# Four extra bf16 matmuls of 448 columns per expert in the expert loop of a two-layer metaformer kernel

## The chip, the cores and the metric

The kernel runs on one core of one Trainium2 chip. The metric is the device time of one execution in microseconds (us), the median of three runs. The profile is one further execution, recorded by the hardware profiler.

## What is computed

The input is an image batch of 16 x 128 x 128 x 128 floats. Each of two layers adds a token mixer (a random-feature attention in layer 0, a depthwise convolution in layer 1) and then a feed-forward part with 64 experts. The change lies in the experts alone. Each expert takes its 8 best tokens of each of the 16 images, pools them, and puts the pooled row through two small matrix products with a GELU between them:

```python
logits = jnp.einsum('bsd,ed->bse', x, gate_w) + gate_b
probs = jax.nn.softmax(logits, axis=1)
vals, idx = jax.lax.top_k(probs.transpose(0, 2, 1), K)          # K = 8, E = 64 experts
...
pooled = jnp.einsum('bked,bke->bed', gathered, topv)
h = jnp.concatenate([pooled.transpose(1, 0, 2), ones], axis=-1)
h = jax.nn.gelu(jnp.einsum('ebd,edh->ebh', h, weight1), approximate=False)   # D = 128 -> H = 512
h = jnp.concatenate([h, ones], axis=-1)
out = jnp.einsum('ebh,eho->ebo', h, weight2)                    # H = 512 -> O = 128
...
outputs = outputs.at[jnp.arange(Bn)[:, None], flat_idx].add(weighted)
```

## The kernel before

```python
pe.wait_ge(w_in[r], 32 * (i + 1))
until(pe, biased, i, r + 1 - R)
```

`until` is a wait on a counter that belongs to a ring of four.

Of the kernel before, what the change touches and what calls it, by code (L numbers as in the profile page):

```python
# [5 lines left out]
BF16 = mybir.dt.bfloat16  # L6
# [11 lines left out]
T = 16  # L18
CH = T * 128
E, HID = 64, 512  # L20
R1 = C + 2
K_AMP = 6.0 ** 0.5
DN = CR ** -0.25
# [448 lines left out]
def settle(eng):  # L472

    eng.sem_inc(SETTLED[0], 1)  # L474
# [16 lines left out]
def until(eng, flow, i, n):  # L491

    eng.wait_ge(flow.sem, i * flow.per + (flow.per + n))  # L493
# [115 lines left out]
def tile_statistics(nc, g, s, t, rows):  # L609
    last = nc.vector.bn_stats(g.bn[:, s % 4, t, :], rows[:, t, 2:R1])  # L610
    if t == 3:
        last.then_inc(g.stats.sem, 1)
# [31 lines left out]
def gate_divide(nc, pool, g, k, i, s, rows):  # L644
# [4 lines left out]
    by = g.rn.rs[:, s % 2, :].rearrange("p (t a) -> p t a", a=1).broadcast_to([128, 4, E])  # L649
    nc.gpsimd.tensor_tensor(g.divided[:, (s // 2) % 2, :, s % 2, :], rows[:, :, R1:R1 + E], by, ALU.mult).then_inc(g.rn.dev.sem, 1)  # L650

# [94 lines left out]
def queries(nc, sem, p, k, nb, scratch):  # L746

    steps = 2 * nb
    with ExitStack() as scope:
# [6 lines left out]
        qt = sb("qa_qt", [128, 2, 512])  # L756
        x1 = sb("qa_x1", [128, 8, 4, R1 + E])
        rs = sb("qa_rs", [128, 4 * T])
# [31 lines left out]
        with nc.Block() as block:  # L790
            @block.sync
            def _(sp):
# [7 lines left out]
                def body(i, s, live):  # L800
# [10 lines left out]
                    if live(RO + ST):  # L811
# [5 lines left out]
                        sp.dma_start(sink[bass.ds(i2 // 2, 1), bass.ds(i2 % 2, 1), s2, :, :, :]  # L817
                                     .rearrange("b j x y d -> (b j x) y d"), x1[:, s2 % 8, :, 0:R1]).then_inc(stored[s2 % 8], 16)

# [54 lines left out]
            def _(act):  # L874
# [3 lines left out]
                def body(i, s, live):  # L878
# [13 lines left out]
                    if live(TU):  # L892
# [4 lines left out]
                        for e in range(2):  # L897
                            last = nc.scalar.copy(x1[:, s2 % 8, 2 * e:2 * e + 2, 2:R1 + E],  # L898
                                                  ps[:, 2 + 4 * e, 0:2 * (C + E)].rearrange("p (t d) -> p t d", t=2))
# [18 lines left out]
            def _(dve):  # L918
# [3 lines left out]
                def body(i, s, live):  # L922
# [10 lines left out]
                    if live(RO):  # L933
                        until(dve, x_out, i, s - RO + 1)
                        until(dve, inv, i, s - RO + 1)
                        for e in range(2):
                            for a in range(2):
                                row = x1[:, s2 % 8, 2 * e + a, 2:R1 + E]
                                last = nc.vector.scalar_tensor_tensor(row, ps[:, 4 + e, 193 * a:193 * a + 192],  # L939
# [73 lines left out]
def experts(nc, sem, p, k, nb, layer, rows):  # L1013

    tag = f"e{layer}_"
# [3 lines left out]
    with ExitStack() as scope:  # L1020
# [35 lines left out]
        ps = scope.enter_context(nc.psum_tensor(tag + "ps", [128, 8, 512], F32))  # L1056
# [3 lines left out]
        if layer == 0:  # L1060
            with nc.Block() as block:
                @block.vector
                def _(dve):
                    nc.vector.tensor_tensor(k.total[:, :], k.totals[:, 0, :], k.totals[:, 1, :], ALU.add)
# [146 lines left out]
        with ExitStack() as inner:  # L1211
            def sbi(name, shape, dt=F32):
                return inner.enter_context(nc.sbuf_tensor(tag + name, shape, dt))
            W1 = sbi("W1", [128, R, HID])
            W2 = sbi("W2", [128, R, 4, C])
            hb = sbi("hb", [128, R, 4, nb])
            hg = sbi("hg", [128, R, 4, nb])
            ob = sbi("ob", [nb, R, C])
            w_in = [sem(tag + f"w_in{r}") for r in range(R)]
            up, biased, active, down, moved = (Flow(sem(tag + n), R) for n in ("up", "biased", "active", "down", "moved"))  # L1220
            o_out = [sem(tag + f"o_out{r}") for r in range(R)]
            with nc.Block() as block:
                def expert_loop(eng, body):
                    for r in range(R):
                        body(0, r, True)
                    with eng.Fori(1, E // R) as i:
                        for r in range(R):
                            body(i, r, False)

                @block.sync  # L1230
                def _(sp):
                    def body(i, r, first):
                        until(sp, down, i, r + 1 - R)
                        settle(sp)
                        e = bass.ds(i, 1)
                        sp.dma_start(W1[:, r, :], p.weight1[layer].rearrange("(i r) d h -> i r d h", r=R)[e, r, 0:C, :]
                                     .rearrange("a d h -> (a d) h")).then_inc(w_in[r], 16)
                        sp.dma_start(W2[:, r, :, :], p.weight2[layer].rearrange("(i r) h o -> i r h o", r=R)[e, r, 0:HID, :]
                                     .rearrange("a (q p) o -> (a p) q o", p=128)).then_inc(w_in[r], 16)
                    expert_loop(sp, body)  # L1240

                @block.tensor
                def _(pe):
                    up.prime(pe)
                    down.prime(pe)

                    def second(i, r):
                        until(pe, active, i, r + 1)
                        until(pe, moved, i, r + 1 - R)
                        for q in range(4):  # L1250
                            last = nc.tensor.matmul(ps[0:nb, 4 + r, 0:C], hg[:, r, q, :], W2[:, r, q, :], start=q == 0, stop=q == 3)
                        last.then_inc(down.sem, 1)

                    def body(i, r, first):
                        pe.wait_ge(w_in[r], 32 * (i + 1))
                        until(pe, biased, i, r + 1 - R)
                        pooled_e = PT[:, :, :].rearrange("p (i r) b -> p i r b", r=R)[:, bass.ds(i, 1), r, :] \
                            .rearrange("p a b -> p (a b)")
                        for q in range(4):
                            last = nc.tensor.matmul(ps[:, r, nb * q:nb * q + nb], W1[:, r, 128 * q:128 * q + 128], pooled_e,  # L1260
                                                    start=True, stop=True)
                        last.then_inc(up.sem, 1)
                        if not (first and r == 0):
                            second(*((i, r - 1) if r else (i - 1, R - 1)))
                    expert_loop(pe, body)
                    second(E // R - 1, R - 1)

                @block.vector
                def _(dve):
                    biased.prime(dve)  # L1270
                    moved.prime(dve)

                    def out(i, r):
                        until(dve, down, i, r + 1)
                        if not (isinstance(i, int) and i == 0):
                            dve.wait_ge(o_out[r], 16 * i)
                        nc.vector.tensor_copy(ob[:, r, :], ps[0:nb, 4 + r, 0:C]).then_inc(moved.sem, 1)

                    def body(i, r, first):
                        until(dve, up, i, r + 1)  # L1280
                        until(dve, active, i, r + 1 - R)
                        bias = b1T[:, :, :].rearrange("p (i r) q -> p i r q", r=R)[:, bass.ds(i, 1), r, :] \
                            .rearrange("p a (q z) -> p (a q) z", z=1).broadcast_to([128, 4, nb])
                        nc.vector.tensor_tensor(hb[:, r, :, :], ps[:, r, 0:4 * nb].rearrange("p (q b) -> p q b", q=4), bias,
                                                ALU.add).then_inc(biased.sem, 1)
                        if not (first and r == 0):
                            out(*((i, r - 1) if r else (i - 1, R - 1)))
                    expert_loop(dve, body)
                    out(E // R - 1, R - 1)

                @block.scalar
                def _(act):
                    active.prime(act)

                    def store(i, r):
                        until(act, moved, i, r + 1)
                        e = bass.ds(i, 1)
                        act.dma_start(k.moe.rearrange("(i r) b o -> i r b o", r=R)[e, r, :, :].rearrange("a b o -> (a b) o"),
                                      ob[:, r, :]).then_inc(o_out[r], 16)

                    def body(i, r, first):
                        until(act, biased, i, r + 1)
                        until(act, down, i, r + 1 - R)
                        nc.scalar.activation(hg[:, r, :, :], hb[:, r, :, :], ACT.Gelu).then_inc(active.sem, 1)
                        if not (first and r < 2):
                            store(*((i, r - 2) if r >= 2 else (i - 1, R + r - 2)))
                    expert_loop(act, body)
                    store(E // R - 1, R - 2)
                    store(E // R - 1, R - 1)
                    for r in range(R):  # L1310
                        act.wait_ge(o_out[r], 16 * (E // R))
# [910 lines left out]
```

## Time and profile before

| | us |
|---|---|
| median of 3 runs | 9353.16 (9338.29 to 9358.85) |
| the profiled execution, its own time | 9358.66 |
| its span, first to last instruction | 9357.0 |
| PE busy over the span | 7658.5 (82%) |
| DVE busy over the span | 7191.4 (77%) |
| expert loop of layer 0 | 4809.7 to 5045 |
| expert loop of layer 1 | 8284.2 to 8520 |

PE is TensorE's matmul side and PEld its weight loads, which overlap. PEclk is the clock that was granted to TensorE, as a share of the full 2.4 GHz: it is granted at either 1.0 (2.4 GHz) or 0.5 (1.2 GHz), and a number between is a mean over time. Line numbers are those of the kernel before. In the changed kernel the lines of the loop stand some lines further down (1260 becomes 1267, 1251 becomes 1254).

### The profile page before, as it was taken

The page shows a single profiled execution, that of the slowest core. Times are in us where ns is not written, and L with a number is a line of the kernel's source. Part 1 is how long each engine was busy: PE and PEld are TensorE (multiplying, and loading weights), DVE is VectorE, ACT ScalarE, POOL GpSimd, SP SyncE. Part 2 cuts the span into 40 slices and gives each one's busy share as a digit, 9 for nine tenths or more (in the row PEclk, how much of TensorE's full clock was granted, in tenths as well). Part 3 has the DMA queues.
Part 4 walks back from the last instruction along what each step waited for, and adds up shares of the span by engine and source line. Part 5 has one row for each costly group of instructions (what it writes and reads, how often), then busy time and mean ns, then how long its engine had stood idle before and what let it go on. Part 6 is the DMA issues. An engine that isn't in the chain of part 4 may idle for free. (4 is left out here: it accounts for less than half of the span.)

```text
span 9357.0 us, 229420 instructions
## 1 busy us (share of the span) xinstructions
PE 7658.5 (82%) x63295; PEld 6897.5 (74%) x63295; DVE 7191.4 (77%) x21083; ACT 5119.9 (55%) x14354; POOL 6255.4 (67%) x9120
## 2 busy tenths in 40 slices
PE   7999999989899999989457588888888888277666
PEld 6888888888888888889446577777777777156444
DVE  7999999989889888989714688888888888525222
ACT  4666666678888888888400145555555555200222
POOL 5777777768787777878421578787787788312443
PEclk9999999999999999999756899999999999656666
DMA  2112112133333333333123356556565564232999
GB/s 86 72 72 76 72 72 75 64 89 107 98 106 102 98 107 101 104 105 102 51 85 91 118 152 173 148 161 166 144 165 165 146 173 126 56 99 75 365 402 384
DMA packets 1035522, 1204.81 MB, mean 129 GB/s; under 512 B 125968, under 2 KB 849552, under 8 KB 1001744
## 3 DMA queue, kind: packets, MB, share of 16 engines
q1 hardware_dynamic: 677776, 771.03, 27.6%
q10 hardware_dynamic: 307840, 274.24, 10.0%
q0 software_dynamic: 49152, 151.18, 4.2%
q8 instruction: 266, 4.36, 0.2%
q14 instruction: 488, 4.00, 0.1%
HBM read 777.92 MB, written 417.11 MB: 128 GB/s over the span
## 5 line engine op out<-in xcount | busy, mean ns | idle before, releaser
L1714 PE MATMUL ps_conv<-cv_parts,cv_band 128*128 128x127 f16 (+1 forms) x12288 | 1625.9, 232 | 252.2 <-DMA cv_band<-bands 131.2
L1714 PEld LDWEIGHTS ps_conv<-cv_parts,cv_band 128*128 128x128 bf16 x12288 | 1340.4, 149 | 416.0 <-issue 213.1
L1714 PE MATMUL ps_conv<-cv_signs,cv_band 128*128 128x127 f16 (+1 forms) x12288 | 1618.6, 231 | 0.0
L1714 PEld LDWEIGHTS ps_conv<-cv_signs,cv_band 128*128 128x128 f16 x12288 | 1315.6, 149 | 0.0
L1963 POOL TENSOR_TENSOR cv_norm<-cv_x,cv_mean 128x512 f32<-128x512 f32 x512 | 806.2, 1575 | 423.6 <-DVE cv_parts L1902 359.2
L1848 DVE SCALAR_TENSOR_TENSOR cv_x<-ps_conv,unscale,cv_x 128x128 f32<-128x128 f32 x2048 | 798.0, 458 | 336.1 <-PE ps_conv L1714 333.2
L848 PE MATMUL ps_queries<-ctx,qa_qt 128*128 (+1 forms) x4096 | 834.5, 349 | 205.4 <-ACT qa_qt L903 107.9
L848 PEld LDWEIGHTS ps_queries<-ctx,qa_qt 128*128 128x128 f32 x4096 | 682.1, 196 | 309.4 <-issue 145.4
L889 ACT ACTIVATE qa_qp<-qa_qb,qa_bias,qa_sc 128x128 f32<-128x128 f32 x2048 | 842.0, 491 | 1.3 <-POOL qa_bias L983 1.3
L248 PE MATMUL ps_keys<-wk,ka_x 128*128 128x192 f32 x4096 | 841.8, 328 | 0.0
L309 ACT ACTIVATE ka_kp<-ka_kb,ka_bias,ka_sc 128x128 f32<-128x128 f32 x2048 | 841.1, 484 | 0.0
L1763 ACT ACTIVATE cv_parts<-cv_norm 128x512 f16<-128x512 f32 x512 | 323.0, 631 | 866.1 <-POOL cv_norm L1965 830.3
L838 PE MATMUL ps_queries<-wq,qa_x 128*128 128x192 f32 x4096 | 753.5, 327 | 8.4 <-DMA qa_x<-in_x 5.2
L1965 POOL TENSOR_TENSOR cv_norm<-cv_norm,cv_rs 128x512 f32<-128x512 f32 x512 | 728.3, 1422 | 40.2
L954 DVE SCALAR_TENSOR_TENSOR qa_qb<-ps_queries,qa_rs,bq 128x192 f32<-128x192 f32 x2048 | 710.2, 410 | 56.7 <-PE ps_queries L838 49.4
L344 DVE SCALAR_TENSOR_TENSOR ka_kb<-ps_keys,ka_rs,bk 128x192 f32<-128x192 f32 x2048 | 746.0, 410 | 8.9 <-PE ps_keys L248 4.4
L259 PE MATMUL ps_keys<-ka_kp,ka_xt 128*128 128x129 f32 x4096 | 645.3, 281 | 104.2 <-ACT ka_kp L309 104.2
L939 DVE SCALAR_TENSOR_TENSOR qa_x<-ps_queries,qa_dinv,qa_x 128x192 f32<-128x192 f32 x2048 | 704.7, 407 | 0.1
L259 PEld LDWEIGHTS ps_keys<-ka_kp,ka_xt 128*128 128x128 f32 x4096 | 576.4, 192 | 140.4 <-issue 77.5
L838 PEld LDWEIGHTS ps_queries<-wq,qa_x 128*128 128x128 f32 x4096 | 655.9, 191 | 10.9 <-DMA qa_x<-in_x 5.5
L898 ACT COPY qa_x<-ps_queries 128x384 f32<-128x384 f32 x1024 | 439.9, 481 | 381.1 <-PE ps_queries L863 291.7
L248 PEld LDWEIGHTS ps_keys<-wk,ka_x 128*128 128x128 f32 x4096 | 643.6, 191 | 0.1
(296 smaller groups left out, 20664.9 us busy)
## 6 DMA issues: line engine op xcount, KB each, us to landing
cv_band<-bands SPq DMA_DIRECT2D x4096, 38.2 KB, 2.1
x_wide<-qa_x SPq DMA_DIRECT2D x512, 260.0 KB, 3.8
cv_x<-x_wide ACTq DMA_DIRECT2D x256, 520.0 KB, 4.1
ka_x<-in_x SPq DMA_DIRECT2D x128, 1024.0 KB, 4.6
qa_x<-in_x SPq DMA_DIRECT2D x128, 1024.0 KB, 6.7
x_rows<-cv_x ACTq DMA_DIRECT2D x256, 512.0 KB, 4.3
tc_x<-x_rows SPq DMA_DIRECT2D x512, 256.0 KB, 9.0
out<-tc_o POOLq DMA_DIRECT2D x512, 256.0 KB, 6.2
```

The costliest lines, as they stand in the source:

```text
L248: last = nc.tensor.matmul(ps[:, u % 4, 192 * e:192 * e + 192], x[:, s, 128 * t:128 * t + 128], k.wk[:, :], start=True, stop=True)
L259: last = nc.tensor.matmul(ps[:, 6 + s % 2, 0:129], xt[:, s, t, 0:128], kp[:, s % 2, t, :], start=t == 0, stop=t == T - 1)
L309: last = nc.scalar.activation(kp[:, s % 2, t, 0:128], kb[:, s, t, 64:192], ACT.Exp, bias=bias[:, s, t:t + 1], scale=sc[:, s, t:t + 1])
L344: last = v.scalar_tensor_tensor(kb[:, s, t, :], ps[:, u % 4, 192 * e:192 * e + 192], rs[:, s, t:t + 1], k.bk[:, :], ALU.mult, ALU.add)
L838: last = nc.tensor.matmul(ps[:, e, 192 * a:192 * a + 192], x[:, c, 128 * tt:128 * tt + 128], k.wq[:, :], start=True, stop=True)
L848: last = nc.tensor.matmul(ps[:, 4 + e, 193 * a:193 * a + 193], qt[:, s2 % 2, 128 * t:128 * t + 128], k.ctx[:, bass.ds(i2 // 2, 1), :].rear ...
L889: last = nc.scalar.activation(qp[:, s2 % 2, t, :], qb[:, s2 % 8, t, 64:192], ACT.Exp, bias=bias[:, h, tt:tt + 1], scale=sc[:, h, tt:tt + 1])
L954: last = nc.vector.scalar_tensor_tensor(qb[:, s % 8, t, :], ps[:, e, 192 * a:192 * a + 192], rs[:, tt:tt + 1], k.bq[:, :], ALU.mult, ALU.add)
L1714: last = nc.tensor.matmul(out[:, to], weights.bitcast(BF16) if kind == 0 else weights, moving, start=dy == 1 and step == 0, stop=dy == 2 a ...
L1848: last = v.scalar_tensor_tensor(X[:, q, :, 2 + c], ps[:, u % 4, 128 * n:128 * n + 128], k.unscale[:, c:c + 1], X[:, q, :, 2 + c], ALU.mult ...
L1963: gp.tensor_tensor(norm[:, u % 2, :, :], x, by_row[0], ALU.subtract).then_inc(made.sem, 1)
L1965: gp.tensor_tensor(norm[:, u % 2, :, :], norm[:, u % 2, :, :], by_row[1], ALU.mult).then_inc(made.sem, 1)
```

## The change

At the start of an expert, after its two waits, PE does four matmuls more. The stationary operand is 128 x 128 and the moving one 128 x 448 of a bf16 tile `steady` filled with 1.0; the result goes to columns 64 to 511 of PSUM bank r, which nothing reads. The tile is filled once per layer by DVE at the start of the block, and PE waits for that once. The four are there for each of the 64 experts of each layer, 512 in all. Nothing else is changed.

```diff
@@ -18,6 +18,7 @@
 T = 16
 CH = T * 128
 E, HID = 64, 512
+STEADY = 4
@@ -1216,6 +1217,8 @@
             hb = sbi("hb", [128, R, 4, nb])
             hg = sbi("hg", [128, R, 4, nb])
             ob = sbi("ob", [nb, R, C])
+            steady = sbi("steady", [128, 448], BF16)
+            steady_in = sem(tag + "steady_in")
@@ -1254,6 +1257,10 @@
                     def body(i, r, first):
                         pe.wait_ge(w_in[r], 32 * (i + 1))
                         until(pe, biased, i, r + 1 - R)
+                        if first and r == 0:
+                            pe.wait_ge(steady_in, 1)
+                        for _ in range(STEADY):
+                            nc.tensor.matmul(ps[:, r, 64:512], steady[:, 0:128], steady[:, :], start=True, stop=True)
@@ -1267,6 +1274,7 @@
                 @block.vector
                 def _(dve):
+                    nc.vector.memset(steady[:, :], 1.0).then_inc(steady_in, 1)
                     biased.prime(dve)
                     moved.prime(dve)
```

On PE, the start of the expert loop of layer 0 reads as follows before. A row is a line, an instruction, what it writes and reads (`e_PT` and `e_W` are the pooled rows and the weights, `e_hg` the activated rows), its shape, and how many follow one another:

```order
L1242 UNCONDITIONAL_BRANCH
L1260 MATMUL e_ps<-e_PT,e_W 128x16 x8
L1251 MATMUL e_ps<-e_W,e_hg 16x128 x4
L1260 MATMUL e_ps<-e_PT,e_W 128x16 x4
L1251 MATMUL e_ps<-e_W,e_hg 16x128 x4
```

The same place of the changed kernel:

```order
L1245 UNCONDITIONAL_BRANCH
L1263 MATMUL e_ps<-e_steady 128x448 x4
L1267 MATMUL e_ps<-e_PT,e_W 128x16 x4
L1263 MATMUL e_ps<-e_steady 128x448 x4
L1267 MATMUL e_ps<-e_PT,e_W 128x16 x4
L1254 MATMUL e_ps<-e_W,e_hg 16x128 x4
L1263 MATMUL e_ps<-e_steady 128x448 x4
L1267 MATMUL e_ps<-e_PT,e_W 128x16 x4
L1254 MATMUL e_ps<-e_W,e_hg 16x128 x4
```

Four matmuls of 448 columns now stand ahead of each first product, so they follow the second product of the expert before the last.

On DVE, the start of the same block in the changed kernel (before, the MEMSET isn't there):

```order
L1275 UNCONDITIONAL_BRANCH
L1277 MEMSET e_steady 128x448
L1292 TENSOR_TENSOR e_hb<-e_ps,e_b1T 128x64 x2
L1285 COPY e_ob<-e_ps 16x128
L1292 TENSOR_TENSOR e_hb<-e_ps,e_b1T 128x64
```

One instruction has been put ahead of the first bias; the rest of DVE's list is as it was.

## Rows read from the trace of the kernel before

**Rows 1.** The page: busy tenths and clock in 40 slices
```profile
PE   7999999989899999989457588888888888277666
PEclk9999999999999999999756899999999999656666
```
**Rows 2.** Stretches: us, busy and count by engine, clock, DMA share, GB/s
```profile
4809.70:5045.00 235.30, 232.98 (x1024) 180.52 (x1024) 32.22 (x128) 16.38 (x64) 0.00 (x0) 0.50 0.49 142
8284.20:8520.00 235.80, 232.94 (x1024) 180.48 (x1024) 32.23 (x128) 16.38 (x64) 0.00 (x0) 0.50 0.49 142
```
**Rows 3.** PE's timeline in the loop: start, us, engine, line
```profile
4932.40 1.89 PE L1260 MATMUL e_ps<-e_PT,e_W 128*128 x8
...
4934.22 1.89 PE L1251 MATMUL e_ps<-e_W,e_hg 128*16 128x128 f32 x8
...
4936.03 1.89 PE L1260 MATMUL e_ps<-e_PT,e_W 128*128 x8
```
**Rows 4.** Waits, 4805 to 5045: us, times, longest
```profile
ACT e_hg L1304 <- DVE e_hb L1284: 216.9, 64, 4.5
...
DVE e_hb L1284 <- PE e_ps L1260: 114.5, 64, 6.2
...
PE e_ps L1260 <- DMA e_W<-in_L_ffn_weight: 5.4, 2, 4.7
```
**Rows 5.** Timeline where the loop of layer 0 ends
```profile
5043.41 0.28 DVE L1277 COPY e_ob<-e_ps 16x128 f32<-16x128 f32 x1 [1.43 <-PE e_ps L1251]
5045.57 0.50 SPq L1337 DMA_DIRECT2D e_O<-moe_out  x1
...
5056.31 1.97 PE L1364 MATMUL e_ps<-ident,e_wide 128*128 128x128 f32 x8 [12.94 <-DVE e_wide L1394]
```
**Rows 6.** Stretches of combine and `to_channels`, columns of rows 2
```profile
5068.00:5078.20 10.20, 6.40 (x54) 5.85 (x53) 9.96 (x37) 0.00 (x0) 3.02 (x3) 1.00 0.04 13
...
9000.20:9010.30 10.10, 7.57 (x32) 5.77 (x31) 2.08 (x3) 2.34 (x4) 3.27 (x7) 0.50 1.04 412
9010.40:9017.10 6.70, 3.37 (x24) 2.37 (x24) 2.08 (x3) 1.75 (x3) 3.65 (x7) 1.00 1.04 412
```
**Rows 7.** PE's timeline in those stretches
```profile
5063.72 5.87 PE L1376 MATMUL e_ps<-e_part,e_same 128*128 128x128 f32 x32 [5.44 <-DVE e_same L1434]
...
5071.28 3.84 PE L1376 MATMUL e_ps<-e_part,e_same 128*128 128x128 f32 x32 [1.25 <-DVE e_same L1434]
...
9006.85 4.11 PE L2066 MATMUL ps_tc<-ident,tc_x 128*128 128x128 f32 x20 [0.63 <-DMA tc_x<-x_rows]
```
**Rows 8.** PE's timeline in the convolution, at clock 1.0
```profile
5999.53 1.02 PE L1732 MATMUL ps_conv<-cv_xt,cv_wgate 128*128 128x512 f32 x2
6000.39 0.28 PE L1714 MATMUL ps_conv<-cv_parts,cv_band 128*128 128x128 f16 x2
...
6001.88 1.04 PE L1724 MATMUL ps_conv<-ident,cv_xr 128*128 128x128 f32 x8
6002.76 0.28 PE L1714 MATMUL ps_conv<-cv_parts,cv_band 128*128 128x128 f16 x2
```
**Rows 9.** L1238, 4805 to 5045: its issues and their landing
```profile
L1238 SPq DMA_DIRECT2D e_W<-in_L_ffn_weight x64: 373/373/732, 4806.6 to 5031.5; - x64
...
DMA to landing us min/median/max: 2.8/2.9/5.6
```
**Rows 10.** Timeline of the loop's start and of a reload
```profile
4805.05 0.42 DVE L1195 COPY e_b1T<-e_ps 128x256 f32<-128x256 f32 x1
...
4809.71 1.89 PE L1260 MATMUL e_ps<-e_PT,e_W 128*128 128x16 f32 x8 [4.69 <-DMA e_W<-in_L_ffn_weight]
...
4812.28 1.89 PE L1260 MATMUL e_ps<-e_PT,e_W 128*128 128x16 f32 x8 [0.68 <-DMA e_W<-in_L_ffn_weight]
...
4814.10 1.89 PE L1251 MATMUL e_ps<-e_W,e_hg 128*16 128x128 f32 x8
...
4816.75 0.38 SPq L1238 DMA_DIRECT2D e_W<-in_L_ffn_weight  x1
```

## The prediction, made before the changed kernel was run

> **What bounds the kernel now.** I read the page first. PE is the busiest engine over the whole span, but two stretches stand out in the 40 slices: around slice 21 and slice 36 PE is busy while its clock digit falls to 5 and 6 [rows 1]. Next come the stretches by themselves. In both expert loops PE is busy for 233 of 235 us, DVE for 32 and ACT for 16, the DMA engines are in use 0.49 of the time, and the granted clock is 0.50 from end to end, that is 1.2 of 2.4 GHz [rows 2]. Then the timeline: an expert takes 3.64 us from one first product to the next (4932.40 to 4936.03), 1.82 for its first product and 1.82 for the second product of the expert ahead, with nothing between them [rows 3]. Last the waits: DVE and ACT wait for PE in all 64 experts, and PE waits twice for weights, only at the start [rows 4]. So the loops are bound by PE alone, at half its clock. What follows a loop begins only when it has ended: the combine part's first DMA is issued 2.2 us after the last copy and its first matmul comes 11 us later [rows 5]. A microsecond saved in a loop is therefore one saved in the kernel, and a cost there is paid in full.
>
> **The change, part by part.**
>
> *The four matmuls at full clock.* No bf16 matmul of 448 columns stands in the trace. The nearest rows are in the convolution, at clock 1.0: 24 f16 matmuls of 128 columns go from 6000.39 to 6001.88, 0.062 each; 8 f32 ones of 128 columns take 0.88, 0.11 each; two f32 ones of 512 columns take 0.86, 0.43 each [rows 8]. F16 costs a little over half of f32 for equal columns. So 448 columns cost 0.217 us by f16's pace per column (0.062 x 448 / 128), and 0.188 by half of the 512-column pace (0.43 / 2 x 448 / 512). The long one has less of a fixed part, so I take 0.19, and 0.76 for four. The bounds are 0.75 and 0.87. Their weight loads are of 16-bit data, as those of the f16 rows, where load and matmul together fit in 0.062, so they are hidden.
>
> *The four at half clock.* Twice that, 1.50 to 1.74. I take 1.55. An expert would then take 3.64 + 1.55 = 5.19 us.
>
> *What they do to the clock.* This decides the sign. Busy as it is, PE has no full clock in the loops [rows 2]. What it does there is to alternate: 1.8 us of matmuls that move 16 columns each, then 1.8 us with 128 columns [rows 3]. Elsewhere the clock rose after broad matmuls in a row. In the combine part 32 f32 matmuls of 128 columns began at 5063.72 at half clock, and the clock is 1.0 from 5068.0. In the last stage 20 transposes of 128 columns began at 9006.85, and the clock is 1.0 from 9010.4 [rows 6, 7]. It also stays up over gaps: in both full-clock stretches PE is busy only 6.4 of 10.2 and 3.4 of 6.7 us [rows 6]. With the change, the second product (1.82 at half clock) and the four new matmuls (1.55) stand next to each other, 3.4 us of broad work out of 5.19, where there were 1.8 out of 3.64. That is nearly the length of the runs that preceded the two rises. Once the clock is up, the gap between broad runs is the first product alone, about 1 us, shorter than the 1.25 us of idle time that the combine part's full-clock stretch holds ahead of its second run [rows 7]. I expect the clock to rise within the first two or three experts and to stay.
>
> The Trainium skill says in "TensorE: Matmul & The Clock Gate", "What's actually happening", that the gate follows how busy PE has lately been, the half clock being its state at rest. By busy time alone the loops would already run at full clock, and the change would only add 0.76 x 128 = 97 us. The row with 233 of 235 us busy at 0.50 disagrees with so plain a reading, and I go by the row.
>
> *The kernel's own 16 MATMULs at full clock.* If all of it scales, 3.64 becomes 1.82. The other bound is the pace of the 32-run at clock 1.0, 3.84 / 32 = 0.12 with its tail [rows 7], hence 16 x 0.12 = 1.92, and above that the part of 3.64 that isn't pace: at half clock, twice the 0.11 gives 16 x 0.22 = 3.52, some 0.12, and if the extra change from one kind of matmul to another costs as much again, 0.24 in all. That makes 2.16. I take 1.95, nearer to the scaled value, since both halves are PE's own work and every one of the full-clock rows came out at about half.
>
> An expert is then 1.95 + 0.76 = 2.71 us; bounds 1.82 + 0.75 = 2.57 and 2.16 + 0.87 = 3.03.
>
> *The weight loads of the first product.* With 16 columns moved, its 0.22 us a piece must be the load of 128 x 128 f32, not the matmul. That has to speed up too. Each of the 32 in the combine part has such a load, and they go at 0.12 [rows 7].
>
> [...]
>
> *The DMA reload.* The load of expert e is issued when expert e - 4 is done, and is needed two experts' time later, now 7.3 us, then 5.4. The second product that ends at 4815.92 is followed by the W2 issue at 4816.75 [rows 10], 0.83 later, and a load lands after 2.9 [rows 9]: 3.7 in all, so 1.7 are to spare. The DMA share would rise from 0.49 to 0.49 x 3.64 / 2.71 = 0.66.
>
> *The fill of the tile, and the start.* One DVE write of 128 x 448 falls between 4805.5, when DVE is done with b1T, and 4809.71, when PE gets its first weights [rows 10]; without that cover I'd put it at DVE's copy beside it, 0.42. Costed at nothing. The first experts run at half clock: about two of them at 5.19 in place of 2.71 cost 5.0, less the 0.68 us in which PE waits for expert 1's weights and can now work: 4 per loop, between 2.5 and 6.
>
> *Sum.* 64 x (3.64 - 2.71) = 59.5, less 4, is 55.5 per loop, 111 for both. The profiled execution's own time is 9358.66, which gives 9247.7. It stands 5.5 above the median of the runs shown, so I forecast 9242. With the bounds: 2 x (64 x 1.07 - 2.5) = 132 gives 9221; 2 x (64 x 0.61 - 6) = 66 gives 9287.
>
> **The rivals.**
>
> 1. *The clock doesn't rise, or not for long* (0.08; slower). The place is PE's clock in the loops. The broad run of 3.4 us is a little shorter than what stood ahead of both rises (4.3 and 3.5 us), and 1.8 us of narrow work follows. At half clock throughout the cost is 1.55 x 128 = 198, so 9551. With a clock that comes and goes, the break-even is where 2.71 x + 5.19 (1 - x) = 3.64, x = 0.62 of the experts at full clock; at one half it is 3.95 per expert, +40, 9393. Against it: in the last stage the clock rises again and again with waits between groups of transposes (rows 6 are one instance of it), and PE is busy 7.6 of 10.1 us there before a rise.
>
> 2. *The reload becomes the wait* (0.04; still faster). If the landing under the higher load went to the 5.6 that the opening burst shows [rows 9], two experts would need 0.83 + 5.6 = 6.4 us, 3.2 each. The gain is 2 x (64 x 0.44 - 4) = 48, so 9305. Against it: those 5.6 belong to eight loads queued at once.
>
> 3. *The f32 weight loads keep their pace* (0.02; no change). The first product stays at 1.82 and the expert is 1.82 + 0.97 + 0.76 = 3.55: 2 x (64 x 0.09 - 4) = 4, so 9349. The 32-run speaks against it.
>
> **How the numbers follow.** The forecast's case has 0.86: clock up in both loops, PE still the bound. A measurement of this kernel tells about 0.2% (19 us) from no change. Faster by more than that is the forecast and rival 2, 0.90. Within 0.2% is rival 3, 0.02. Slower is rival 1, 0.08. The range runs over the bounds of the forecast's own case, 9221 to 9287, rounded to 9220 and 9290; most of the other cases lie outside it, with a small part of the forecast's own, 0.18 together.
>
> **What the new profile would show.** Clock 1.0 from 10 or 15 us after the start of each loop; experts 2.6 to 2.8 us apart; the four new matmuls about 0.19 apart; 8 MATMULs of the first product in about 0.95; the loops 177 to 185 us long in place of 235; no PE wait for weights after the first experts; every other stage as it was. I am wrong if the loop's clock stays at 0.50, with experts 5.2 us apart, or if PE waits for `W1` and `W2` in each expert.

## The result: 9236 us, the clock rises in both loops

The changed kernel takes 9236.16 us (median of 4 runs, 9225.59 to 9257.53), the kernel before 9356.01 us (4 runs, one more than in the table above, 9338.29 to 9364.78). The ratio is 0.9873, with a 95% interval of 0.9853 to 0.9892. The forecast was 9242, with a range of 9220 to 9290.

The page of the changed kernel, its busy tenths and clock, against [rows 1]. Counted from 0, slices 21 and 36 hold much of the two expert loops; the clock digit goes from 6 to 8 in both:

```profile
PE   7999999989899899999628588888888888457666
PEclk9999999999999999999858799999999999768666
```

The stretches of the changed kernel that answer to [rows 2]: the first part of each loop, then the rest of it. The columns are us, busy time and count of PE, PEld, DVE, ACT and POOL, granted clock, DMA share, GB/s.

```profile
4808.50:4822.00 13.50, 13.47 (x54) 9.43 (x55) 1.23 (x5) 0.77 (x3) 0.00 (x0) 0.50 0.50 148
4823.50:4984.00 160.50, 160.50 (x1221) 124.85 (x1221) 30.70 (x122) 15.62 (x61) 0.00 (x0) 1.00 0.68 195
8221.40:8236.00 14.60, 14.60 (x58) 10.14 (x59) 1.23 (x5) 0.77 (x3) 0.00 (x0) 0.50 0.46 140
8237.00:8397.40 160.40, 160.35 (x1218) 124.44 (x1217) 30.72 (x123) 15.62 (x61) 0.00 (x0) 1.00 0.68 194
```

The clock is 0.50 for the first 14 us of each loop and 1.00 from there to the end. PE is as busy as before, 160.5 of 160.5 us: it does more work in less time. PE's timeline around the rise in layer 0 shows both paces. L1263 is the extra matmuls, L1267 the first product, L1254 the second:

```profile
4817.95 1.73 PE L1267 MATMUL e_ps<-e_PT,e_W 128*128 128x16 f32 x8
4819.61 1.89 PE L1254 MATMUL e_ps<-e_W,e_hg 128*16 128x128 f32 x8
4821.43 1.68 PE L1263 MATMUL e_ps<-e_steady 128*128 128x448 bf16 x4
4822.90 1.15 PE L1267 MATMUL e_ps<-e_PT,e_W 128*128 128x16 f32 x8
4823.98 1.05 PE L1254 MATMUL e_ps<-e_W,e_hg 128*16 128x128 f32 x8
4824.96 0.93 PE L1263 MATMUL e_ps<-e_steady 128*128 128x448 bf16 x4
4825.73 0.96 PE L1267 MATMUL e_ps<-e_PT,e_W 128*128 x8
4826.62 1.05 PE L1254 MATMUL e_ps<-e_W,e_hg 128*16 128x128 f32 x8
4827.60 0.93 PE L1263 MATMUL e_ps<-e_steady 128*128 128x448 bf16 x4
```

The second product (4819.61) and the extra matmuls (to 4822.90) are 3.3 us of broad work (matmuls that move 128 or 448 columns) in a row, and the clock rises just behind them, at 4823.3. The same 3.3 us stood one expert earlier, from 4814.66 to 4817.95, and the clock didn't rise behind those. From then on an expert takes 2.64 us (4824.96 to 4827.60): 0.77 for the extra four, 0.89 for the first product, 0.98 for the second. At half clock it took 4.95 (4816.48 to 4821.43), and before the change 3.64 [rows 3].

Where the 120 us of the two spans (9357.0 and 9236.8) are is read from stretches that end where the loops end. The kernel before, then the changed one; in each the second row is the loop of layer 0, the fourth that of layer 1:

```profile
4500.00:4809.70 309.70, 80.27 (x500) 76.06 (x499) 145.77 (x519) 61.69 (x153) 130.93 (x235) 0.60 0.13 33
4809.70:5043.40 233.70, 232.98 (x1024) 180.52 (x1024) 31.94 (x127) 16.38 (x64) 0.00 (x0) 0.50 0.49 143
5043.40:8284.20 3240.80, 2482.14 (x28357) 2160.49 (x28357) 2552.31 (x6770) 1445.76 (x2971) 2343.11 (x1549) 0.91 0.50 138
8284.20:8518.10 233.90, 232.94 (x1024) 180.48 (x1024) 31.96 (x128) 16.38 (x64) 0.00 (x0) 0.50 0.49 143
8518.10:9357.00 838.90, 546.34 (x2624) 403.22 (x2624) 309.05 (x659) 149.86 (x256) 341.67 (x579) 0.69 0.85 327
```

```profile
4500.00:4808.50 308.50, 78.80 (x489) 74.87 (x487) 144.34 (x515) 59.74 (x143) 129.42 (x228) 0.60 0.13 32
4808.50:4984.20 175.70, 175.65 (x1280) 135.37 (x1280) 31.93 (x127) 16.39 (x64) 0.00 (x0) 0.96 0.66 190
4984.20:8221.40 3237.20, 2488.64 (x28357) 2168.90 (x28358) 2542.02 (x6771) 1446.49 (x2971) 2348.34 (x1549) 0.91 0.52 139
8221.40:8397.40 176.00, 175.95 (x1280) 135.58 (x1280) 31.95 (x128) 16.39 (x64) 0.00 (x0) 0.96 0.66 190
8397.40:9236.80 839.40, 538.38 (x2624) 399.29 (x2624) 309.02 (x659) 149.90 (x256) 341.52 (x579) 0.70 0.84 326
```

The loops give 58.0 and 57.9 us. The other three stretches differ by 1.2, 3.6 and -0.5 us, which is little beside the 26 and 32 us between single executions of either kernel. The waits of the changed kernel from 4800 to 4984, against [rows 4], and the landing of W2, against [rows 9]:

```profile
ACT e_hg L1312 <- DVE e_hb L1292: 160.5, 64, 5.8
DVE e_hb L1292 <- PE e_ps L1267: 107.7, 64, 6.6
PE e_ps L1263 <- DMA e_W<-in_L_ffn_weight: 4.7, 1, 4.7
```

```profile
DMA to landing us min/median/max: 2.8/3.0/5.3
```

PE waits for weights once, at the start. The higher DMA share (0.49 to 0.68) costs the landing 0.1 us.

### The profile page after: what moved, and what is told of

Read it like the earlier page. It is cut to its first block and busy times, and to the rows that moved or that the text cites. A ratio compares the mean times of both kernels' runs of the same rounds, so it can differ in the third digit from the quotient of the medians.

```text
span 9236.8 us, 230447 instructions
## 1 busy us (share of the span) xinstructions
PE 7538.8 (82%) x63807; PEld 6807.2 (74%) x63807; DVE 7181.8 (78%) x21085; ACT 5120.9 (55%) x14354; POOL 6260.3 (68%) x9120
```

## The experiments

Two questions are open after the result: is it really the columns that bring the clock up, and must the loop be fed all the time, at 0.77 us per expert, or only once? The theory: broad matmuls bring the clock up, and then the loop's own 16 MATMULs hold it. The rival: the extra ones are needed in each expert. All edits are against the changed kernel unless said otherwise.

### Four extra matmuls that move 64 columns

```diff
-nc.tensor.matmul(ps[:, r, 64:512], steady[:, 0:128], steady[:, :], start=True, stop=True)
+nc.tensor.matmul(ps[:, r, 64:128], steady[:, 0:128], steady[:, 0:64], start=True, stop=True)
```

> Four bf16 matmuls per expert as in the changed kernel, but each moves 64 columns in place of 448. Theory A (it is the columns moved that bring the clock up): the clock stays at 0.50 in both loops, and the extra work is paid: 4 x 0.05 to 0.1 us, an expert at 3.85 to 4.05 us, the kernel at 9385 to 9410 us. Theory B (a few more matmuls at this place do it, however narrow, by their number or by the change in the rhythm of waits): the clock goes to 1.0, an expert takes about 1.87 + 0.2 = 2.05 us, and the kernel is at about 9165 us.

Measured: 9375.85 us, ratio to before 1.0015 (1.0005 to 1.0024). The stretch of layer 0's loop:

```profile
4792.00:5030.00 238.00, 238.00 (x1245) 187.46 (x1246) 31.16 (x124) 16.14 (x63) 0.00 (x0) 0.50 0.49 140
```

PE is busy without a break, with the four extra matmuls in each expert, and the clock stays at 0.50. The number of matmuls and their place are not what does it. A matmul of fewer columns is also a shorter one, and this run doesn't part the two. The extra cost is smaller than expected: an expert takes 3.83 us, 0.19 more than before, and the kernel is below the 9385 to 9410 us of theory A.

### One and two extra matmuls

```diff
-STEADY = 4
+STEADY = 1
```

> One bf16 matmul of 448 columns per expert in place of four. Theory A (one makes too little of it): the broad run at half clock is 1.82 + 0.37 = 2.2 us of 4.0, the clock stays at 0.50, an expert takes 3.64 + 0.36 = 4.00 us, and the kernel 9360 + 128 x 0.36 = 9406 us. Theory B (any extra broad matmul brings it up): it comes up, an expert takes 1.87 + 0.19 = 2.06 us, or up to 2.3 where weights are waited for, and the kernel 9145 to 9185 us, if the waits don't bring the clock down again.

> Two bf16 matmuls of 448 columns per expert in place of four. Theory A (four are more than is needed to bring the clock up): it comes up in the first ten experts, an expert takes 2.64 - 2 x 0.19 = 2.26 us, and the kernel 9236 - 128 x 0.38 = 9187 us, a little more for a longer start. Theory B (the broad run, 1.82 + 0.75 = 2.6 us at half clock, is too short, where the one of the changed kernel is 3.3 us): the clock stays at 0.50, an expert takes 3.64 + 0.75 = 4.39 us, and the kernel 9356 + 96 = 9452 us.

The run with two has `STEADY = 2` at the same place.

Measured: with one 9372.71 us, ratio 1.0019 (1.0009 to 1.0028), clock 0.50 in both loops, 3.83 us per expert. With two 9186.1 us, ratio 0.9812 (0.9796 to 0.9829), clock up at the fourth and the third expert, 2.26 us per expert. Layer 0's loop with one, and with two from the rise on:

```profile
4800.00:5041.00 241.00, 240.07 (x1068) 186.71 (x1068) 31.44 (x125) 16.14 (x63) 0.00 (x0) 0.50 0.47 138
```

```profile
4818.00:4956.00 138.00, 137.71 (x1099) 113.01 (x1099) 30.68 (x122) 15.62 (x61) 0.00 (x0) 1.00 0.80 228
```

Two are enough to bring the clock up, and four cost 0.38 us per expert more than two (2.64 against 2.26). One isn't enough. With two, the broad work in a row ahead of the rise in layer 0 was 2.5 us, the 1.82 of a second product and 0.72, and theory B of that run, that this is too short, is out. PE's timeline of the run with one shows why its cost is less than the 0.36 us per expert that was expected:

```profile
4897.81 0.56 PE L1263 MATMUL e_ps<-e_steady 128*128 128x448 bf16 x1
4898.15 1.73 PE L1267 MATMUL e_ps<-e_PT,e_W 128*128 x8
4899.81 1.89 PE L1254 MATMUL e_ps<-e_W,e_hg 128*16 128x128 f32 x8
4901.63 0.56 PE L1263 MATMUL e_ps<-e_steady 128*128 128x448 bf16 x1
```

The extra one takes 0.34 us, but the first product goes from 1.82 [rows 3] to 1.66, since its first weight load now runs under the extra matmul.

### The tile filled with zeros

```diff
-nc.vector.memset(steady[:, :], 1.0).then_inc(steady_in, 1)
+nc.vector.memset(steady[:, :], 0.0).then_inc(steady_in, 1)
```

> The changed kernel, with the tile of the extra matmuls filled with 0.0 in place of 1.0. Theory A (the clock follows that matmuls are executed, whatever they multiply): the same as the changed kernel, clock 1.0 from the fourth expert on, 2.64 us per expert, 9236 us within 10. Theory B (the values count, through the work in the array): the clock doesn't rise, the loop is at 3.64 + 1.3 = 4.95 us per expert, and the kernel at about 9520 us.

Measured: 9242.41 us, ratio 0.9876 (0.9861 to 0.9891), clock 1.00 from the third or fourth expert, 2.64 us per expert, as with ones. What is multiplied doesn't matter.

### Extra matmuls ahead of the first four experts only

```diff
-for _ in range(STEADY):
+for _ in range(STEADY if first else 0):
```

> The four bf16 matmuls stand only ahead of the first four experts of each loop; the other 60 experts have none. Theory A (a full clock, once it is there, is held by the loop's own 16 MATMULs): the start is that of the changed kernel (clock up at the fourth expert, about 15 us in), and then an expert takes 2.64 - 0.77 = 1.87 us, or a little more if the reload of the weights (0.83 us to the issue and 2.9 to the landing, 3.7 over two experts) becomes the wait, 1.9 to 2.1. The loop is about 17 + 60 x 1.9 = 131 us in place of 176, and the kernel 9145 to 9175 us. Theory B (the loop must be fed all the time): the clock falls back to 0.50 within a few experts of the last extra matmul, an expert takes 3.64 again, and the kernel stands within 0.2% of the kernel before.

Measured: 9328.99 us, ratio 0.9973 (0.9961 to 0.9984). Neither theory holds as it stood: the clock was 1.00 for 20.5 us in layer 0 and for 37.5 in layer 1, longer than the extra matmuls lasted, and then fell for the rest of the loop. PE's timeline in layer 0, where it fell, at 4828.0:

```profile
4819.73 1.06 PE L1267 MATMUL e_ps<-e_PT,e_W 128*128 x8
4820.72 1.05 PE L1254 MATMUL e_ps<-e_W,e_hg 128*16 128x128 f32 x8
4822.00 1.06 PE L1267 MATMUL e_ps<-e_PT,e_W 128*128 x8 [0.23 <-DMA e_W<-in_L_ffn_weight]
4822.99 1.05 PE L1254 MATMUL e_ps<-e_W,e_hg 128*16 128x128 f32 x8
4824.33 1.06 PE L1267 MATMUL e_ps<-e_PT,e_W 128*128 x8 [0.30 <-DMA e_W<-in_L_ffn_weight]
4825.32 1.05 PE L1254 MATMUL e_ps<-e_W,e_hg 128*16 128x128 f32 x8
4827.04 1.06 PE L1267 MATMUL e_ps<-e_PT,e_W 128*128 x8 [0.67 <-DMA e_W<-in_L_ffn_weight]
4828.03 1.89 PE L1254 MATMUL e_ps<-e_W,e_hg 128*16 128x128 f32 x8
```

At 1.97 us per expert the reload has 3.9 us in place of 5.3, PE begins to wait for weights, 0.23, 0.30, 0.67, and 1 us behind the third wait the clock is gone. In layer 1 the same follows waits of 0.21, 0.45 and 0.21. But there PE had also waited 0.22, 0.26 and 0.70 us for weights before, between 8284.2 and 8293.8, and the clock stayed up behind the longest of them for 16 us:

```profile
8293.83 1.06 PE L1267 MATMUL e_ps<-e_PT,e_W 128*128 x8 [0.70 <-DMA e_W<-in_L_ffn_weight]
```

Two things coincide in this run, the waits and the lack of extra matmuls.

### The same with the two weight loads split

W1 of a slot is free after the first product and W2 isn't needed before the second. Each gets a semaphore of its own, so both have three experts' time or more. PE's matmuls are the same as in the run before.

```diff
+w2_in = [sem(tag + f"w2_in{r}") for r in range(R)]
 ...
 def body(i, r, first):                                  # SP
-    until(sp, down, i, r + 1 - R)
+    until(sp, up, i, r + 1 - R)
     settle(sp)
     ...                                                 # load W1, tells w_in[r]
+    until(sp, down, i, r + 1 - R)
+    settle(sp)
     ...                                                 # load W2, tells w2_in[r]
 def second(i, r):                                       # PE
+    pe.wait_ge(w2_in[r], 16 * (i + 1))
 ...
 def body(i, r, first):                                  # PE
-    pe.wait_ge(w_in[r], 32 * (i + 1))
+    pe.wait_ge(w_in[r], 16 * (i + 1))
```

> The extra matmuls stand only ahead of the first four experts, as in an earlier run where the clock was 1.0 for 20.5 us (layer 0) and 37.5 us (layer 1) and then fell, just after PE had waited 0.23, 0.30 and 0.67 us for weights. New here: each weight has its own semaphore, W1 of an expert is loaded when the first product four experts earlier is done, W2 when the second is, and PE waits for W2 only ahead of the second product, so both have at least three experts' time. Theory A (the loop's own 16 MATMULs hold the clock, and it was the waits for weights that let it fall): PE waits for no weights after the start, the clock stays at 1.0 to the end of both loops, an expert takes 1.9 to 2.0 us, and the kernel 9360 - 2 x (235 - 17 - 60 x 1.95) = 9160 us, between 9140 and 9175. Theory B (the fall came for lack of extra matmuls, and the waits only stood beside it): the clock falls after 20 to 40 us all the same, and the kernel stays at about 9330 us.

> The kernel before with only the loads split, and no extra matmul at all. Theory A (at half clock nothing waits for weights, and the loop can't bring the clock up by itself): clock 0.50 in both loops, an expert takes 3.64 us, and the kernel is within 0.2% of the kernel before. Theory B (it is the earlier loads that gain): faster by 20 us or more.

Measured: with the extra matmuls ahead of the first four experts 9138.36 us, ratio 0.9775 (0.9759 to 0.9791), the four executions between 9132 and 9155; the split alone, an edit of the kernel before without any extra matmul, 9355.17 us, ratio 0.9996 (0.9987 to 1.0006). The start and the rest of both loops of the first, then the loops of the second:

```profile
4790.40:4800.00 9.60, 9.58 (x38) 6.65 (x38) 0.73 (x3) 0.51 (x2) 0.00 (x0) 0.50 0.66 201
4800.50:4924.00 123.50, 123.47 (x1001) 103.53 (x1000) 31.22 (x124) 15.87 (x62) 0.00 (x0) 1.00 0.83 255
8159.20:8169.00 9.80, 9.80 (x39) 6.87 (x39) 0.73 (x3) 0.51 (x2) 0.00 (x0) 0.50 0.64 201
8169.50:8292.90 123.40, 123.36 (x1000) 103.38 (x999) 31.21 (x124) 15.88 (x62) 0.00 (x0) 1.00 0.82 255
```

```profile
4802.00:5030.00 228.00, 226.93 (x1000) 176.10 (x999) 31.17 (x124) 16.13 (x63) 0.00 (x0) 0.50 0.49 147
8290.00:8510.00 220.00, 219.96 (x968) 170.64 (x968) 30.22 (x120) 15.36 (x60) 0.00 (x0) 0.50 0.49 148
```

With the waits for weights taken away, the clock stays at 1.00 to the end of both loops, 1.97 us per expert, with no extra matmul behind the fourth expert. The earlier loads by themselves gain nothing. PE's instructions on the matmul side are those of the run before, so it was the waits, and not the lack of extra matmuls, that the clock fell for there. The same work has two paces, each of which lasted for whole loops: 3.64 us per expert at half clock, which no loop without extra matmuls left, and 1.97 at full clock. This version beats the changed kernel as well (ratios 0.9775 and 0.9873, intervals apart). That waits are the only thing by which the clock can fall is not shown, and the runs that follow speak against it.

### The extra matmuls ahead of the loop only

Fourteen in a row, ahead of PE's first wait for weights, and none in the loop; first with the loads as before, then with the loads split.

```diff
 up.prime(pe)
 down.prime(pe)
+pe.wait_ge(steady_in, 1)
+for _ in range(14):
+    nc.tensor.matmul(ps[:, 0, 64:512], steady[:, 0:128], steady[:, :], start=True, stop=True)
 ...
-for _ in range(STEADY):
+for _ in range(0):
```

> No extra matmul in the loop; instead 14 bf16 matmuls of 448 columns in a row ahead of PE's first wait for weights, in a stretch where PE waits 4.7 us for the first DMA anyway. At half clock 14 take 14 x 0.365 = 5.1 us, a little less once the clock rises. Theory A (a full clock is held by the loop's own work): clock 1.0 from about the first expert on, every expert at 1.87 to 2.1 us, the loop 120 to 135 us long, and the kernel at 9120 to 9160 us, the fastest of the four. Theory B (the loop must be fed): the clock falls back to 0.50 after the first experts, and the kernel is within 0.2% of the kernel before. A third way: the pair of waits for the first weights lets the clock fall before the loop is dense, with theory A true; then it reads as B here but as A in the run that has the extra matmuls ahead of the first four experts.

> No extra matmul in the loop, 14 ahead of PE's first wait, and the loads split as in the run before (W1 reloaded after the first product, W2 after the second, one semaphore each). Theory A (waits for weights let the clock fall): the clock is 1.0 from the first or second expert to the end of the loop in layer 0, with experts at 1.9 to 2.0 us; in layer 1 the prelude alone has been seen to miss (clock up for 3.4 us only), so there it may be at 0.50 again. With both loops up the kernel is at 9130 to 9150 us, with one at about 9245. Theory B (the loop must be fed): both fall back, 9340 to 9355 us.

Measured: 9345.57 us, ratio 0.9983 (0.9973 to 0.9993), with the loads as before; 9240.9 us with the loads split (ratio 0.986, 0.9832 to 0.9889, of the eight executions up to 9251 us). In the first the clock was up for 13.7 and 3.4 us. The second kernel's ten executions took 9131 once, 9234 to 9251 seven times, and 9336 and 9343. Their mean granted clock over the whole kernel goes in the same three steps: 0.917, 0.903 to 0.905, and 0.895 and 0.892, where the profiled executions of the kernel before and of the one with the loads split and four at the start have 0.894 and 0.915. Those are the times for two, one and no loop at full clock; the profiled one had layer 1 up and layer 0 not, the other way round than expected:

```profile
4803.50:5025.00 221.50, 221.50 (x975) 171.36 (x975) 30.70 (x122) 15.64 (x61) 0.00 (x0) 0.50 0.48 143
8271.70:8395.00 123.30, 123.30 (x1004) 103.97 (x1002) 31.31 (x125) 16.14 (x63) 0.00 (x0) 1.00 0.86 268
```

In layer 0 the clock had been up since 4800.0. It fell at 4803.4, and PE had waited for nothing:

```profile
4799.71 2.00 PE L1272 MATMUL e_ps<-e_PT,e_W 128*128 128x16 f32 x16
4801.63 1.05 PE L1261 MATMUL e_ps<-e_W,e_hg 128*16 128x128 f32 x8
4802.61 1.19 PE L1272 MATMUL e_ps<-e_PT,e_W 128*128 128x16 f32 x8
4803.73 1.89 PE L1261 MATMUL e_ps<-e_W,e_hg 128*16 128x128 f32 x8
```

So a wait is not the only thing that goes ahead of a fall. The loop opens with two first products in a row, 1.9 us of 16-column matmuls, which is where it differs from the steady part; in layer 1 the same opening came behind the same 14 matmuls, and the clock stayed. What decides between the two isn't shown. That the time of the single executions belongs to the number of loops rests on their mean clocks and on the sizes (a loop is worth about 103 us, 62 experts x 1.67); only one of them was profiled.

### Both: ten ahead of the loop and four ahead of each of the first four experts, loads split

```diff
+pe.wait_ge(steady_in, 1)
+for _ in range(10):
+    nc.tensor.matmul(ps[:, 0, 64:512], steady[:, 0:128], steady[:, :], start=True, stop=True)
 ...
 for _ in range(STEADY if first else 0):
```

> The split loads, with four extra matmuls ahead of each of the first four experts as in the fastest run so far (9138 us), and besides 10 of them in a row ahead of PE's first wait for weights, 3.6 us of half-clock work inside a wait of 4.7 us. Theory A (the clock comes up one or two experts earlier): the first three experts, 3.0 + 4.95 + 2.9 us until now, take 2 x 2.6 + 2 us or so, 3 to 5 us less per loop, and the kernel is at 9128 to 9134 us. Theory B (the rise still comes at the second or third expert, since it follows the run of broad work that stands in the loop): no difference from 9138 us that the measurement tells.

Measured: 9148.72 us, ratio 0.9774 (0.9761 to 0.9787), against 0.9775 without the ten. In the profile the clock rises as the first expert begins (4806.1 in layer 0), and the time from the first expert's first product to the last expert's is 125.9 us in place of 129.9. But that first one starts later, since PE now does the ten until 4806.1, and from the last transpose of `b1` to the end of the loop it is 133.9 against 137.4 us. The 3.5 us per loop, 7 in all, are below what the runs can tell, so this version stands beside the one without the ten.

### Four extra matmuls ahead of every fourth expert, loads as before

```diff
-for _ in range(STEADY):
+for _ in range(STEADY if first or r == 0 else 0):
```

> The loads as in the kernel before (not split). The four extra matmuls stand ahead of the first four experts and then of every fourth one only. Theory A (what lets the clock fall is a wait for weights, and four matmuls in four experts' time slow the loop enough to keep such waits short, and bring the clock back if it falls): mean time per expert 1.97 + 0.67 / 4 = 2.14 us, loop 17 + 60 x 2.14 = 145 us, kernel 9360 - 2 x 88 = 9184 us, up to 9200 with short waits. Theory B (one expert in four is too seldom, waits for weights grow as in the run without any and the clock stays down after the fall): 9330 to 9390 us, with experts at 3.64 and every fourth at 4.95.

Measured: 9208.2 us, ratio 0.9834 (0.9819 to 0.9849). In layer 0 the clock holds for 58 us, and then it comes and goes:

```profile
4814.50:4872.00 57.50, 55.58 (x437) 44.98 (x437) 12.59 (x50) 6.40 (x25) 0.00 (x0) 1.00 0.83 231
4872.50:4975.00 102.50, 99.49 (x611) 77.04 (x609) 17.90 (x71) 9.22 (x36) 0.00 (x0) 0.77 0.66 182
```

PE is idle for 1.9 of the first 57.5 us; 1.4 of them are five waits for weights of 0.19 to 0.42 us. Then the clock falls, as in the run that has four at the start only. Here it comes back, after 3 us or after 24. The time is 8 us above the upper figure of theory A and far below theory B's. In spite of the stretches at half clock it is faster than four in each expert (0.9834 and 0.9873, intervals apart). From two in each (0.9812), where the clock never fell, the intervals don't tell it.

## Why the prediction was right

It was right in time (9242 against 9236) and in the mechanism: the loop ran at half clock, the extra broad matmuls brought it up, and PE's own work gave back more than they cost. The gain was forecast at 111 us and measured at 120 (9356.01 - 9236.16). Of these 9 us, 5 lie in the loops (58 each in place of 55.5) and 4 in stretches that the change doesn't touch; two terms of the sum were off in opposite directions and in part made up for each other. By its steps:

- *What bounds the kernel.* Both loops shrank by what PE saved, 58.0 and 57.9 us, and the rest of the kernel by almost nothing. The barriers at the loops' ends let the gain through in full.
- *The four at full clock.* 0.19 each and 0.77 in all, against 0.76.
- *The four at half clock.* The step that was too dear: 1.55 forecast, 4.95 - 3.64 = 1.31 measured. Four take 1.47, but the first product is 0.16 shorter behind them, and I hadn't counted that. The same overlap made the runs with one and with four narrow matmuls cheaper than I expected, 0.19 us per expert in both.
- *What they do to the clock.* It rose and stayed, as forecast. The argument for it was weaker than it looked. I went by the length of the broad run, 3.4 us against the 4.3 and 3.5 that stood ahead of two rises. But a run of 3.3 us passed without a rise in this kernel, and with two extra matmuls a run of 2.5 was enough. I also argued that the clock outlasts gaps, from a stretch of the combine part at full clock; that stretch ends at 5078.2, and 6.8 us at half clock follow:

```profile
5078.20:5085.00 6.80, 3.90 (x18) 3.90 (x19) 6.56 (x27) 0.00 (x0) 1.70 (x2) 0.50 0.06 20
```

  The run with one extra matmul shows that rival 1, half clock throughout and slower, was not far off: with one it was the outcome.
- *The own MATMULs.* 1.87 against 1.95, of which 0.89 is the first product. Nearly all of it scaled with the clock. Without the extra matmuls they take 1.97, since the first weight load of the first product is no longer hidden.
- *The weight loads.* Eight f32 loads now fit in 0.89 us. Rival 3 is out. The Trainium skill ("TensorE: Matmul & The Clock Gate", "LDWEIGHTS (loading the stationary operand)") puts a load at its columns divided by 1.2, in ns, which is an estimate of 107 ns for 128 columns. The first product behind extra matmuls takes 0.89 / 8 = 0.11 us a load at full clock, near that figure, and 1.66 / 8 = 0.21 at half clock, so the time follows the clock here.
- *The reload.* Not waited for, and landing after 3.0 us. Rival 2 didn't come about at 2.64 us per expert. It did at 1.97, in the run with the extra matmuls at the start only, and by a way that I hadn't seen: the waits of 0.2 to 0.7 us cost little themselves, but the clock fell behind them, and with the waits taken away it didn't.
- *The start.* The clock rose within the fourth expert, 15 us in, where I had it after about two. It cost 64 x 1.00 - 58 = 6 us per loop, not 4. Against that, an expert saved 1.00 us in place of 0.93.

PE was busy for 238 of 238 us at 0.50 with the narrow matmuls, and for 123.5 of 123.5 at 1.00 with the loads split and four at the start. The Trainium skill says in "TensorE: Matmul & The Clock Gate", "What's actually happening", that the gate follows how busy PE has lately been. Read by the profile's busy time, that disagrees with these rows.

What stays open is what exactly makes the clock fall. With two extra matmuls PE also waited for weights, 0.23 us once in layer 0 and 0.21 and 0.34 in layer 1, and the clock stayed up. With the extra ones at the start only it outlasted a wait of 0.70 in layer 1 and fell behind shorter ones. And with 14 ahead of the loop and the loads split it fell in layer 0 without any wait. No run was made that sets the length of a wait.

## What to carry to other kernels

Read the granted clock beside PE's busy share in each stage. A stage that PE bounds, at 0.50 throughout, can run at nearly half its time (1.97 against 3.64 us here) if something brings the clock up. A few broad matmuls inside its first steps were enough here; the same kind of matmuls ahead of the loop only were not reliable (9131 to 9343 us), and feeding it all the way cost more than was needed. Then look for what makes PE wait at the faster pace, since a short wait can cost the clock and not just itself: here the split of two loads, worth nothing alone (0.9996), made the difference between 9329 and 9138 us.

## What the runs showed of the hardware

- The same f32 matmuls ran at two paces, each for whole loops, 3.64 and 1.97 us per expert, with PE busy all the time in both.
- Zeros bring the clock up as ones do (9242 and 9236 us).
- A 16-bit matmul of 448 columns takes 0.19 us at full clock with the load of its weights included, which itself stands in the trace at 95 ns or more. A wide 16-bit matmul ahead of the f32 ones shortens these as well, since the first f32 load now runs under it: 1.82 to 1.66 us for the first product at half clock, and 0.99 to 0.89 at full clock.
- The clock of the same program may come up in one loop and not in the other, and differently from execution to execution (9131 to 9343 us, mean clock 0.917 to 0.892, with the extra matmuls ahead of the loop only and the loads split).
